# Output sums of a recurrent scan: states as the stationary operand, rows spread by head as the moving one

## What was changed

GpSimd's products go, and with them zr and yr. ScalarE spreads r and k of a round into rbd: for each head of a half, the row times a mask of that head (8 activations for each of the two). For each step TensorE then takes the state itself as weights (128 columns for own states and maps, 64 for helper segments) and 32 moving columns of rbd. ScalarE copies the sums per quarter of a round (4 steps), and 12 DMAs store each quarter. The steps at which TensorE does this follow READOUTS_AT, by the step within a quarter. In the end stage the stored outputs have another layout: the start states are spread by head, the outputs and the share of the start come out of one set of products, ScalarE copies them, and loads and stores go by token.

```diff
-Y_AT = ({14: (0, 12), 15: (0, 8), 16: (0, 4), 18: (0, 8), 19: (1, 6), 21: (1, 12), 23: (1, 14)},
-        {16: (0, 10), 17: (0, 8), 18: (0, 6), 19: (0, 8), 21: (1, 14), 23: (1, 18)},
-        {19: (0, 16), 20: (0, 16), 21: (1, 16), 22: (1, 16)})
+READOUTS_AT = {0: (-1,), 2: (-2, -1), 3: (-1,)}
...
+            def keep_y(b):
+                sp.wait_ge(s_ys, b + 1)
+                for s in range(OWN):
+                    for row, kind, p0 in ((2 * s, 0, s), (2 * s + 1, 0, OWN + s), (2 * OWN + s, 1, s)):
+                        sp.dma_start(bass.AP(kept_y.tensor, row * N * SEG * H + b * NY, [[SEG * H, N], [1, NY]]),
+                                     v(ys, ((b % 2 * 2 + kind) * OWN + s) * NY, (1, NY), p0=p0 * N, n=N)).then_inc(s_k_y[b % 2], 16)
...
-            def readout_products(r, q, part):
...
-                i = gp.tensor_tensor(v(zr, base + (kind - 1) * ZK, (STEPS, OWN), (OT, N), (1, STEPS)),
-                                     states(STEPS * q, m * HW + (kind - 1) * OWN * N, OWN, STEPS),
-                                     v(r_t[r % 2], m * OT + q * SS, (STEPS, OWN), (0, N), (1, STEPS)), ALU.mult)
...
+            def outputs(b):
+                act.wait_ge(s_y, b + 1)
+                need(act, s_k_y[b % 2], 16 * KINDS * OWN * (b // 2))
+                at = b % 2 * 2 * OWN * NY
+                sc.copy(v(ys, at, (1, OWN * NY)), v(ps_f, 0, (1, OWN * NY)))
+                sc.copy(v(ys, at + OWN * NY, (1, OWN * NY), n=FIRST * N),
+                        v(ps_f, OWN * NY, (1, OWN * NY), n=FIRST * N)).then_inc(s_ys, 1)
+            def by_head(p, kind, rows, done):
+                for h in range(HH):
+                    i = sc.activation(v(rbd, (2 * p + kind) * BD + h, (HH, HALVES * OT)), rows, ACT.Identity,
+                                      scale=c_("headones", h * N, (1, 1)))
+                i.then_inc(done, 1)
...
-            def readout(r, pair, rows):
...
-                    i = mm(v(ps_f, m * KINDS * OT + pair * 2 * SS, (OT, KINDS), (1, 2 * SS)),
-                           c_("spread", N - 1 - row, (1, P)),
-                           v(zr, m * ZH + row * OT + pair * 2 * SS, (ZK, KINDS), (1, 2 * SS)), row == 0, row == N - 1)
...
+            def readout(g):
+                r, j = divmod(g, J)
+                q, i_ = divmod(j, STEPS)
+                if j == 0:
+                    pe.wait_ge(s_rbd, r + 1)
+                    pe.wait_ge(s_kbd, r + 1)
+                if i_ == 0:
+                    need(pe, s_ys, QUARTERS * r + q)
+                for kind, step, n in ((0, g, P), (1, g - 1, FIRST * N)):
+                    for m in range(HALVES):
+                        i = mm(v(ps_f, kind * OWN * NY + (i_ * HALVES + m) * HH, (NY, OWN), (1, HH), n=n),
+                               v(ring, step % RING * SW + m * HW + kind * 2 * OWN * N, (1, n)),
+                               v(rbd, (r % 2 * 2 + kind) * BD + (m * OT + q * SS + i_) * HH, (STEPS * HH, OWN), (1, HH)))
+                if i_ == STEPS - 1:
+                    i.then_inc(s_y, 1)
...
-            def share_of_start(c):
...
-                for m in range(HALVES):
-                    for o in range(OWN):
-                        tokens = (OT, rounds_of), (OWN * STEPS, QUARTERS), (1, STEPS)
-                        i = mm(v(part_banks[c][0], m * ET + o * STEPS, *tokens),
-                               v(start_bd, (o * HALVES + m) * P, (1, P)),
-                               v(k_rows, m * OWNED + c * ET + o * STEPS, *tokens))
+            def outputs_of(c):
...
+                for m in range(HALVES):
+                    for o in range(2):
+                        for pair in range(HH // 2):
+                            i = mm(v(part_banks[c][0], m * ET, (1, ET), p0=2 * N * pair, n=2 * N),
+                                   v(start_h, ((m * 4 + pair) * 2 + o) * 2 * N, (1, 2 * N), p0=2 * N * c, n=2 * N),
+                                   v(k_y, m * HH + 2 * pair + o, (H, SEG), p0=2 * N * c, n=2 * N), o == 0, o == 1)
```

More of the change, by code:

```diff
@@ L154, in v, with build @@
     return bass.AP(a.tensor, a.offset + off, [list(a.ap[0])] + [list(d) for d in dims])
-def build(nc, x, params, end_params, down, up, iota_e, vscratch, kept, kept_v, kept_g, out, rounds):
+def build(nc, x, params, end_params, down, up, iota_e, vscratch, kept, kept_y, kept_v, kept_g, out, rounds):
     tiles = rounds // 2
@@ L397, in build @@
         s_state = sem("s_state")
-        s_z = [sem(f"s_z{m}") for m in range(HALVES)]
+        s_rbd = sem("s_rbd")
+        s_kbd = sem("s_kbd")
         s_y = sem("s_y")
-        s_yr = sem("s_yr")
-        s_k_y = sem("s_k_y")
+        s_ys = sem("s_ys")
+        s_k_y = [sem(f"s_k_y{i}") for i in range(2)]
         s_k_gate = sem("s_k_gate")
@@ L442, in build @@
         s_e_sbd = sem("s_e_sbd")
+        s_e_shp = sem("s_e_shp")
+        s_e_shz = sem("s_e_shz")
+        s_e_sh = sem("s_e_sh")
         s_e_ky = sem("s_e_ky")
@@ L586, in end_loads @@
                                              [[QT * C, P // STEPS], [C, STEPS], [1, C]])).then_inc(s_e_kp, 16)
[L588 to L591, removed]
+                for i in range(2):
+                    sp.wait_ge(s_k_y[i], 16 * KINDS * OWN * rounds * QUARTERS // 2)
+                load_y(k_prod, P, FIRST * N, s_e_kp)
                 sp.wait_ge(s_h, 8 * tiles)
+                load_y(k_y, 0, P, s_e_ky)
                 sp.dma_start(v(ew, 0, (1, NEND)), end_params).then_inc(s_k_par, 16)
+                sp.wait_ge(s_e_prp, FIRST)
                 sp.wait_ge(s_k_bv, 16 * rounds)
-                load_kept(k_bv, 2, s_e_kb)
+                load_kept(k_bv, 0, s_e_kb)
                 sp.wait_ge(s_k_gate, 16 * rounds)
-                load_kept(k_gate, 3, s_e_kg)
+                load_kept(k_gate, 1, s_e_kg)
             def keep_silu(u):
@@ L608, in part_x @@
                 for u in range(2):
-                    sp.dma_start(v(o_x[c], u * C, (1, C)), own_x(2 * c + u, 2 * QUARTERS)).then_inc(s_e_x[c], 16)
+                    sp.dma_start(v(o_x[c], u * C, (1, C)), seg_x(c, u)).then_inc(s_e_x[c], 16)
             def part_silu(c):
-                sp.wait_ge(s_k_g, 16 * 2 * (c + 1))
-                sp.dma_start(v(o_g[c], 0, (C, 2), (1, C)), part_rows(kept_g, c)).then_inc(s_e_g[c], 16)
+                sp.wait_ge(s_k_g, 16 * tiles)
+                for u in range(2):
+                    sp.dma_start(v(o_g[c], u * C, (1, C)), part_rows(kept_g, c, u)).then_inc(s_e_g[c], 16)
             def end_store(c):
                 sp.wait_ge(s_e_out, c + 1)
-                sp.dma_start(part_rows(out, c), v(o_x[c], 0, (C, 2), (1, C))).then_inc(s_stored, 16)
+                for u in range(2):
+                    sp.dma_start(part_rows(out, c, u), v(o_x[c], u * C, (1, C))).then_inc(s_stored, 16)
             sp.dma_start(cst[:, :], params).then_inc(s_par, 16)
@@ L633, in _ @@
                     sp.dma_start(x_in[:, :], round_of_x(n + 1)).then_inc(s_x, 16)
[L634 to L637, removed]
-                    for m in range(HALVES):
-                        sp.dma_start(bass.AP(kept.tensor, (4 * P * HALVES + m) * OWNED + (r - 1) * J,
-                                             [[HALVES * OWNED, P], [OWNED // FIRST, FIRST], [1, J]]),
-                                     v(yr, (m * KINDS + 2) * OT, (J, FIRST), (1, J))).then_inc(s_k_y, 16)
+                if turn.scan:
+                    keep_y(QUARTERS * r)
                 if turn.project:
@@ L652, in _ @@
                     sp.wait_ge(s_c3, n + 1)
-                    keep(3, n, v(gate, 0, (OT, HALVES), (1, OT)), s_k_gate)
+                    keep(1, n, v(gate, 0, (OT, HALVES), (1, OT)), s_k_gate)
                     broadcast_v(QUARTERS * n + 1)
+                if turn.scan:
+                    keep_y(QUARTERS * r + 1)
                 if turn.jt and t + 2 in range(tiles):
@@ L657, in _ @@
                     sp.dma_start(x_ff[:, :], own_x(t + 2, 2 * QUARTERS)).then_inc(s_fx, 16)
+                if turn.scan:
+                    keep_y(QUARTERS * r + 2)
                 if turn.project:
@@ L668, in _ @@
                 part_x(c)
+            for c in EP:
                 part_silu(c)
@@ L756, in _ @@
                     if turn.scan:
[L757 to L763, removed]
                         for q, m in VK_AT.get(j, ()):
@@ L798, in _ @@
                     jt = turn.jt + j
+                    if turn.scan and j and j % STEPS == 0:
+                        outputs(QUARTERS * r + j // STEPS - 1)
+                    if turn.readout and j == 0:
+                        outputs(QUARTERS * r - 1)
                     if turn.silu and jt == 0:
@@ L852, in _ @@
                         sc.activation(absz[:, :], absz[:, :], ACT.Ln, bias=1.0).then_inc(s_ln1, 1)
+                    if turn.project and j == 7:
+                        act.wait_ge(s_c1, n + 1)
+                        need(act, s_y, QUARTERS * r)
+                        by_head(nxt, 0, v(r_t[nxt], 0, (1, OW2)), s_rbd)
```

(73 more changed lines are left out.)

111 lines of the change are left out of this document (45 added, 66 removed).

## The program it belongs to

```python
def step(S, inp):                     # S: [b, 16 heads, 16 v, 16 k]
    r_, w_, k_, v_, kk_, b_ = inp
    sab = jnp.einsum('bhvk,bhk->bhv', S, kk_)
    S = S * jnp.exp(w_)[:, :, None, :] + sab[..., None] * b_[:, :, None, :] + v_[..., None] * k_[:, :, None, :]
    y = jnp.einsum('bhvk,bhk->bhv', S, r_)
    return (S, y)
...
out = ((groupnorm(y) + bonus).reshape(B, T, C) * g) @ output.T
x = x + out * silu(experts(layernorm(x)))       # experts: top 10 of 4096 pairs for each of 8 heads
```

## Where the time went without the edit

| what | value |
|---|---|
| median of 3 runs | 1380.7 us |
| the profiled execution, its own time | 1375.27 us |
| its span on the slowest core | 1373.5 us |
| spans of the 8 cores | 1349.2 to 1373.5 us, mean granted TensorE clock 0.895 to 0.858 |
| TensorE busy, weight loads busy | 1144.7 us (83%), 939.0 us (68%) |
| VectorE busy | 1136.6 us (83%) |
| GpSimd busy | 913.0 us (66%) |
| ScalarE busy | 330.1 us (24%) |
| of GpSimd, output products, lines 711 and 707 | 215.0 and 139.3 us |
| VectorE one-hot products, line 1259, min/median/max | 1210/1537/1883 ns |
| chain that ended last | VectorE 40%, TensorE 39%, issue 8%, GpSimd 6%, ScalarE 5% |
| VectorE waiting for ps_u in 250 to 1000 us | 35.2 us, 21 times, longest 3.8 us |

### Its profile

The page is one execution under the profiler, slowest core; times in us unless marked ns, Lnnn a source line. Parts: engine busy times, 40 slices in busy tenths (PEclk is TensorE's granted clock), DMA queues, the critical chain, the costliest instruction groups (busy, mean ns, idle before and its releaser), DMA issues.

```text
span 1373.5 us, 23471 instructions; the slowest of 8 cores (1349.2 to 1373.5 us)
## 1 busy us (share of the span) xinstructions
PE 1144.7 (83%) x8198; PEld 939.0 (68%) x8198; DVE 1136.6 (83%) x3578; ACT 330.1 (24%) x853; POOL 913.0 (66%) x1164
## 2 busy tenths in 40 slices
PE   2666869788878998899979988799979988887987
PEld 2444648676767777687767777687767776766875
DVE  3288789899998998889978998889988998885425
ACT  0421312313050314222230404231231305101013
POOL 0267887778776877678767877678776877774000
PEclk9565969999997999879987999879996999779987
DMA  9201010101010101001010101001010101000161
GB/s 300 91 14 35 16 51 5 34 19 41 22 37 19 41 22 30 26 3 48 14 36 19 41 23 33 23 8 51 12 31 19 38 15 37 11 7 5 40 222 35
DMA packets 81430, 53.96 MB, mean 39 GB/s; under 512 B 53408, under 2 KB 78112, under 8 KB 80288
## 3 DMA queue, kind: packets, MB, share of 16 engines
q1 hardware_dynamic: 81312, 52.47, 13.2%
HBM read 41.97 MB, written 10.49 MB: 38 GB/s over the span
## 4 chain that ended last, share of the span: by engine, by line
DVE 40%; PE 39%; issue 8%; POOL 6%; ACT 5%; DMA 1%; SPq 1%; DVEq 0%; POOLq 0%; ACTq 0%
PE ps_h L1557 11%; PE ps_a L1557 9%; PE ps_u L1557 8%; PE ps_f L1557 8%; DVE t_kk L1516 5%; DVE ring L1533 5%; DVE ps_u L1522 4%; POOL zr L711 2%; DVE scores L1182 2%; PE ps_s L1557 2%; ACT gh L922 2%; DVE scores L1127 1%; POOL t_dvk L736 1%; DVE sel L1191 1%; DVE gh L1277 1%
## 5 line engine op out<-in xcount | busy, mean ns | idle before, releaser
L736 POOL TENSOR_TENSOR t_dvk<-ring,decay 128x384 f32<-128x384 f32 x256 | 228.8, 894 | 228.8 <-DVE ring L1533 228.8
L1557 PE MATMUL ps_u<-t_kk,cst 128*128 128x384 f32 x512 | 263.4, 601 | 129.6 <-DVE t_kk L1516 128.7
L1557 PEld LDWEIGHTS ps_f<-zr,cst 128*128 128x128 f32 x2048 | 274.8, 213 | 20.8 <-issue 8.0
L1557 PE MATMUL ps_f<-zr,cst 128*128 128x96 f32 x2048 | 277.3, 297 | 0.0
L711 POOL TENSOR_TENSOR zr<-ring,r_t 128x256 f32<-128x256 f32 x256 | 215.0, 855 | 0.0
L1557 PEld LDWEIGHTS ps_u<-t_kk,cst 128*128 128x128 f32 x512 | 89.4, 215 | 172.0 <-DVE t_kk L1516 167.7
L1522 DVE TENSOR_TENSOR ps_u<-ps_u,behind 128x384 f32<-128x384 f32 x256 | 142.1, 555 | 76.2 <-PE ps_u L1557 75.2
L1557 PE MATMUL ps_h<-xh,wdown 128*128 128x128 f32 x1024 | 153.4, 312 | 33.0 <-ACT gh L922 32.7
L742 POOL TENSOR_TENSOR t_dvk<-t_dvk,vk 128x128 f32<-128x128 f32 x256 | 162.8, 636 | 24.2
L1557 PEld LDWEIGHTS ps_h<-xh,wdown 128*128 128x128 f32 x1024 | 142.2, 221 | 50.9 <-ACT gh L922 47.3
L1557 PE MATMUL ps_h<-wup,gh 128*128 128x256 f32 x512 | 138.8, 423 | 6.7 <-DVE gh L1277 6.7
(11 more groups left out here) (264 smaller groups left out, 1676.5 us busy)
## 6 DMA issues: line engine op xcount, KB each, us to landing
vk<-v_scratch SPq DMA_DIRECT2D x128, 128.0 KB
x_in<-in_x SPq DMA_DIRECT2D x16, 256.0 KB, 2.8
wdown<-in_down SPq DMA_DIRECT2D x1, 4096.0 KB, 25.4
wup<-in_up SPq DMA_DIRECT2D x1, 4096.0 KB, 36.7
zr<-kept SPq DMA_DIRECT2D x3, 1024.0 KB, 7.4
cst<-in_params SPq DMA_DIRECT2D x1, 2651.5 KB, 12.0
kept_v<-xxx SPq DMA_DIRECT2D x16, 128.0 KB, 1.9
kept<-yr SPq DMA_DIRECT2D x32, 64.0 KB, 2.0
```

The costliest lines, as they stand in the source:

```text
L736: gp.tensor_tensor(v(t_dvk, 0, *STATE), state_after(j - 1), of_step(decay[turn.par], j), ALU.mult).then_inc(s_pd, 1)
L1557: return te.matmul(o, lhs, rhs, start=first, stop=last)
```

## A guess before measuring

The prediction took VectorE to bound the scan, with TensorE behind it only in crowded or slow-clock stretches. Its terms, -20 + 25 - 15 - 25 + 25, gave about -10 to -15 us: 1367 us, between 1332 and 1402.

## Measured

| | kernel before | kernel after |
|---|---|---|
| median | 1385.91 us (1378.52 to 1391.53, 4 runs) | 1547.53 us (1542.65 to 1548.85, 4 runs) |
| span of the slowest core, profiled | 1373.5 us | 1546.8 us |
| mean granted TensorE clock, 8 cores | 0.858 to 0.895 | 0.722 to 0.748 |

What follows compares the result with a forecast made beforehand.

Steps and rivals of the forecast that it cites:

- VectorE bounds the scan: Scan: VectorE busy 9.23 of 9.30 us in ordinary stretches, behind only where TensorE is crowded or at clock 0.50.
- TensorE hardly gets lighter: TensorE's products: 2048 old ones cost 233 us, 2048 new ones about 175 us at 0.06 to 0.11 us each.
- 15 us of relief in the stretches at the lower level: Scan's slow-clock stretches: some 15 us relieved, as products are no longer put there.
- 25 us for readouts in crowded stretches: Scan: about 3 us a tile of the new products falls into TensorE's crowded stretches, 25 us in all.
- 20 us less on VectorE from GpSimd's going: VectorE's one-hots gain about 0.15 us on each of 64, other long products as much again: about 20 us less.
- ScalarE's new work stays off the path: ScalarE gains some 120 us of copies and spreading, claimed to be off the path.
- the tail comes out even: Tail: about 25 us leave; 28 us of output products against 8, plus 5 for spreading and transposes, come back.
- 25 us were to leave it: Tail: four blocks of 3.64 us and the late store and load behind them leave, about 25 us.
- The output products were forecast at 28 us: Tail: 128 instructions of 256 columns at 0.216 us each are 28 us, against 8 us for four old blocks.
- The sum of the terms: Whole kernel: -20 + 25 - 15 - 25 + 25, given as about -10 to -15 us.
- The forecast's own way to the other side: Crowded-step readouts delay ps_u, ScalarE delays expert activations, VectorE no faster: 1405 us; chance 0.23 for slower by over 1%.

## Afterwards

### Why the prediction was wrong

The forecast was 1367 us, between 1332 and 1402; the kernel took 1547.5 us, 12% more than before. The main cause is TensorE's granted clock, above all in steps 5 to 7 of each round, where the projections stand: 0.604 after, 0.978 before, so that VectorE waits for the state sums. These three steps take 22.2 us where they took 14.1, about 130 us over 16 rounds, although TensorE starts 106 products in them where it started 120. With the readouts at steps 6 to 12 left out, 900 of 2048 products, steps 5 to 7 had no readout in any round but the first and still took 19.9 us, at clock 0.600. So 5.8 of the 8.1 us a round, some 93 us, are lost with no readout there, to the other products at the lower clock: 8 projection products, for one, last 1.95 us at clock 0.50 where they last 1.08 at 1.00. The other 2.3 us went with the readouts.

Why the clock falls so far is shown in part. The new products stream fewer columns, and they stand at other steps. Made in the kernel before, fewer columns and (more mildly than in the kernel after) other steps each cost steps 5 to 7 little; the kernel after has both. Taking back one of them in the kernel after raised the clock there, and taking back both raised it more. The kernel before ran at 1379 to 1387 us beside all of these:

| kernel | time, us | us of steps 5 to 7 | clock there |
|---|---|---|---|
| before (96 columns) | 1385.9 | 14.1 | 0.978 |
| before, 40 columns on average, nothing moved | 1451.0 | 14.7 | 0.938 |
| before, 96 columns, output sums spread over more steps | 1408.0 | 16.4 | 0.910 |
| after (32 columns) | 1547.5 | 22.2 | 0.604 |
| after, 84 columns on average, nothing moved | 1490.4 | 18.5 | 0.802 |
| after, 32 columns, readouts moved to emptier steps | 1498.9 | 17.7 | 0.771 |
| after, 84 columns, readouts moved to emptier steps | 1467.1 | 16.2 | 0.891 |

Over the whole span the columns alone lowered the clock of the kernel before from about 0.87 to 0.78 and cost it 64 us, and giving columns back to the kernel after raised its clock from 0.73 to 0.82 and saved 57 us. Moving the readouts saved 49 us, and both together 80 of the 162 us. About half of the slowdown is therefore given back by columns and place together; the other half is not accounted for by them as the runs varied them.

Point by point:

- That VectorE bounds the scan and TensorE only in crowded stretches fits the kernel before, but the row it was read from (VectorE busy 9.23 of 9.30 us) also shows TensorE busy 9.30 of 9.30 at clock 1.00. VectorE was idle for so little because TensorE was just in time. TensorE had 4.1 us of work between two state sums, with projections at full clock; 9.7 us at half clock is over the 4.7 us that a step took there (14.1 us for three). A second engine that is busy 83% was treated as if it had slack.
- "TensorE hardly gets lighter", about 175 us for 2048 products: right as a count, and as a price only at full clock. A block of 16 took 1.62 us there (0.101 us each) and 2.96 us at half clock. On the page the group is busy 303.5 us, where the old products were busy 277.3: TensorE did not get lighter but heavier.
- The step that failed is that of the clock. The forecast took it as given and even booked 15 us of relief in the stretches at the lower level, and no term of the sum let the clock fall. The runs showed a mean clock of 0.72 to 0.75 where it was 0.86 to 0.90; fewer columns alone, in the kernel before, cost 64 us. The cores of the profile before already showed clock and time going together (0.895 with 1349.2 us, 0.858 with 1373.5 us). The Trainium skill, TensorE: Matmul & The Clock Gate, section "What's actually happening", says that the default state is throttled and activity releases it, and that the two levels are 1.2 and 2.4 GHz; the granted clocks of 0.50 and 1.00 in this trace agree with the levels. On the release this trace is less simple: in the kernel after a window of 12 us with TensorE marked busy for all 12 stands at 0.50, and a TensorE shown as 85% busy had a mean clock of 0.72.
- 25 us for readouts in crowded stretches was mis-sized: leaving out 900 of them at steps 6 to 12 gave 74 us, and 900 at the other steps 22 us. It had been priced as added time at full clock, without the waits.
- 20 us less on VectorE from GpSimd's going was too little as busy time: it fell by 60 us, 16 of them on the one-hots, which went from 1600 to 1353 ns. Little of it reached the end: steps 14 to 4 of the next round got shorter, 30.6 us a round against 32.3, and in the others VectorE waited instead. Whether those 1.7 us come from VectorE's faster work or from output sums that left these steps was not separated.
- ScalarE's new work stays off the path: it is busy 110 us more, and TensorE waited for its expert activations 28.0 us after, 32.7 before.
- That the tail comes out even held in sum (131.1 against 128.5 us after the last t_kk) but not in its terms. 25 us were to leave it, and 5 did. The four old readout blocks (14.6 us) went, but TensorE now waits 2.34 us for VectorE before each of four blocks of selection products, and the late store and load had run beside the 40 up products (products with the experts' up weights), which are now on the chain themselves. From the first of these selection blocks to the first product behind the up products 26.9 us pass, where it was 31.8. The output products were forecast at 28 us and took 9.4, against 7.4 for the four old blocks.
- The sum of the terms is 10 us less; the 1367 us are 14 less than the 1380.7 it started from. That is small beside the miss.
- The forecast's own way to the other side (readouts delaying the state sums, the expert activations late, VectorE no faster) went in the right direction for the first of its three reasons alone, and stopped at 1405 us, again for want of the clock.

TensorE in that tail, from the timeline before and, in the second fence, after:

```profile
1297.27 8.90 PE L1557 MATMUL ps_h<-wup,gh 128*128 128x256 f32 x40 [0.78 <-DVE gh L1277]
```

```profile
1453.32 1.01 PE L1560 MATMUL ps_s<-oh,oh_a 80*128 80x32 f16 x32 [2.34 <-DVE gh L1276]
```

The chain of the kernel after there, in order of time (start us, us, what):

```profile
1465.69 0.70 DVE gh L1276
...
1466.44 10.50 PE ps_h L1560 x40
1476.93 3.74 PE ps_a L1767 x32
...
1501.00 2.34 PE ps_a L1560 x19
...
1508.59 1.79 PE ps_f L1560 x14
1510.39 1.70 PE ps_a L1560 x2
```

The 40 up products took 10.50 us at a mean clock of 0.84, where they took 8.90 at clock 1.00 before; the output products run from 1501.00 to 1510.39.

What stays open: with readouts moved to emptier steps and 84 columns the kernel still took 1467.1 us, 88 more than the kernel before beside it. The trace puts 16 us of these in the tail and 66 in the scan, there in steps 5 to 7 (33 us, clock 0.891 against 0.978) and in steps 12 and 13 (47 us, with 16 products at step 12 that had none), less 13 in the others. Its products are also dearer than the old ones: busy 327.0 us in all, against 277.3. Why the clock falls just in steps 5 to 7, and what share of it belongs to weights that change with every product, was not tried. Nor was the extra work of ScalarE and the stores tried by itself; TensorE waited for the copies only once, 1.3 us, after the scan.

### What to carry to other kernels

When TensorE runs with full weight loads for short products, the columns it streams can matter for its clock though they cost little time of their own: look at the granted clock by stretch before making a moving operand shorter. The loss need not lie where the change is. With 40 columns in the kernel before, 2.0 of the 3.7 us a round were lost in steps 8 to 13, which hold 7 of a round's 128 output products. A buffer between producer and consumer is also freedom of place: zr held a whole round, so the sums could wait for empty steps; reading the ring of 8 states directly ties each product to the few steps after its state. An engine that is off the path by a small margin in every step is not slack, and relief on the bounding engine is worth little if the other one gets later by more.

### What the runs showed of the hardware

Leaving work out made TensorE slower: with 14 of 16 products at 32 columns in place of 96 the granted clock fell from about 0.87 to 0.78, while the number of weight loads and of instructions stayed. The lower level nearly doubles the time of such a block: 32 products of the tail took 3.64 us at clock 1.00, and 6.96 at 0.50 with 40 columns in place of 96. At full clock the time depends little on the columns where the weights have 128: a block of 28 lasted 3.26 us with 96 columns and 3.21 with 40 on average. Where half of the products have 64 weight columns it does: a block of 16 lasted 1.79 us with 32 columns and 2.15 with 96.

Small products at different places of the array overlap. The output products of the end stage use 32 x 32 weights at four row and four column positions. From the group view of ps_f after (min/median/max ns, first and last start):

```profile
L1560 PE MATMUL ps_f<-wdown,start_h x32: 602/605/662, 1506.6 to 1509.7; 32*32 32x256 f32 x32
```

One lasts 605 ns, yet the 128 of them, in four such groups, end 9.4 us after the first began, 73 ns each, at a mean clock of 0.82. The Trainium skill, TensorE: Matmul & The Clock Gate, section "The mechanism", says that tiles at different positions hold their own weights and overlap; the trace agrees.

VectorE's f16 and f32 side work got faster when GpSimd lost 329 us of work (the 80 x 2048 one-hots 1600 to 1353 ns, an f32 operation on 128 x 540 from 1091 to 899), while its three state instructions did not (t_kk 545 before, 546 ns after).
